# A preparation cut in four, a bias add on another engine, filler products and a new order in an eight-stage transformer kernel

## The diff under test

It has four parts. The step cw becomes four steps of the same instructions. The shared expert's first bias add, one VectorE instruction on 128x256 for each block, becomes two ScalarE activations on 128x128. At five places TensorE multiplies constants into a bank that is about to be written (`FILL`; the helper `keep_busy` was in the kernel and had nothing to do): 6 products before the first transposes of stage 0, 5 before one product of its first block, 3 before the last block's bias product in the router, 9 before the transposes of the first expert tile, 8 before the transposes of the last block of stage 7. The order strings of all four engines are new; of these only the lines of VectorE around v, and of TensorE around the first I of stage 7, are shown.

```diff
-    9: (("up", 1, "TV"), ("ga", 1, "TAV"), ("dn", 1, "TV"), ("gt", 1, "G"), ("cmb", 1, "V")),
+    9: (("up", 1, "TA"), ("ga", 1, "TAV"), ("dn", 1, "TV"), ("gt", 1, "G"), ("cmb", 1, "V")),
...
-    4: (("init", 1, "G"), ("cw", 1, "V")),
+    4: (("init", 1, "G"), ("cw", 4, "V")),
...
 ORDER = {
     "T": (
...
-        "EGooEsqqtGsqqtEsEtGsEtEGEEGCEEGCEEGCEEGCEEGCEEGCEEpGCEEpGEEGcdgGigjdgkdgjdmjdinkjdcpdjmginkgjdpppdpmpinikoIoIokjgcIm"
-        "jdngominkoIgminkgoIIminikogmjdkngjojdmcdinkjojgmdinkgjomdinikojgkmgndomcdinkjojgmdinkgjomdinikojgkmgndomcdinkjojDdEg"
+        "EGooEsqqtGsqqtEsEtGsEtEGEEGCEEGCEEGCEEGCEEGCEEGCEEpGCEEpGEEGcdgGigjdgkdgjdmjdinkjdcpdjgmpinkgjdpppdpmoinikojogkmdjgn"
+        "mdinkoIoIcmjginkgIojdminikojgkmjngomdinkdIodIcjgminkgIojmdinikojgkmgjnmdinkocdjogmdinkgjomdinikojgkmgjnmdinkoDcdEjog"
...
     "V": (
...
-        "AfBiiiheDfEFheGHfhefheiAfBiiiheDfEFheGHfMhNhiAOMMNNMOBNOMDvENMMOFOGNHNJaacMOOdNcadOcadccadccadcadcdaadccdaacdcdcaadc"
+        "AfBiiiheDfEFheGHfhefheiAfBiiiheDfEFheGHfhNhiAONNOBNODvEvFvGvHNJaaccNNOOddOaaccOddcaacdcadccadcadcdaadccdaacdcdcaadca"
...
-FILL = {}
+FILL = {(0, "xT", 0, 0): 6, (0, "mx", 0, 3): 5, (3, "acc", 15, 0): 3, (8, "tT", 0, 0): 9, (7, "hT", 15, 0): 8}
...
             def shared(step, b, c):
-                if step == "ga":
+                if step == "up":
+                    a.wait_ge(S["small_in"], small_all)
+                    a.wait_ge(*full(9, "u", b))
+                    if b >= 2:
+                        a.wait_ge(*full(9, "ga", b - 2))
+                        a.wait_ge(S["m_sg"], b - 1)
+                    p = bank(9, "u", b)
+                    for m_ in range(2):
+                        m = eng.activation(u9.uT[b % 2][:, m_], p[:, m_ * 128:(m_ + 1) * 128], ACT.Identity,
+                                           bias=bu[:, 0, 14 + m_:15 + m_])
+                    m.then_inc(freed(9, "u", b)[0], 1)
+                elif step == "ga":
                     a.wait_ge(S["small_in"], small_all)
                     a.wait_ge(*full(9, "ga", b))
                     if b >= 2:
@@ -1741,17 +1752,21 @@
 
 
                     v.wait_ge(*loaded(4))
-                    centre(w.wq.rearrange("p k n -> p (k n)"), 32)
-                    centre(w.wk, 16)
-                    centre(w.wd[:, 0:256], 16)
-                    centre(w.bqk, 32)
-                    v.settle()
-                    eng.tensor_tensor(w.wd[:, 0:256], w.wd[:, 0:256], w.wk, ALU.subtract)
-                    eng.tensor_tensor(w.wd[:, 256:512], w.wd[:, 256:512], w.wv, ALU.subtract)
-                    bv3 = w.bv.rearrange("p (h e) -> p h e", e=16)
-                    for k in range(2):
-                        m = eng.tensor_scalar(w.bvs[k], bv3, side[k], None, ALU.mult)
-                    m.then_inc(S["l2_cw"], 1)
+                    if c == 0:
+                        centre(w.wq.rearrange("p k n -> p (k n)"), 32)
+                    elif c == 1:
+                        centre(w.wk, 16)
+                        centre(w.wd[:, 0:256], 16)
+                    elif c == 2:
+                        centre(w.bqk, 32)
+                    else:
+                        v.settle()
+                        eng.tensor_tensor(w.wd[:, 0:256], w.wd[:, 0:256], w.wk, ALU.subtract)
+                        eng.tensor_tensor(w.wd[:, 256:512], w.wd[:, 256:512], w.wv, ALU.subtract)
+                        bv3 = w.bv.rearrange("p (h e) -> p h e", e=16)
+                        for k in range(2):
+                            m = eng.tensor_scalar(w.bvs[k], bv3, side[k], None, ALU.mult)
+                        m.then_inc(S["l2_cw"], 1)
                 elif step == "na":
                     v.wait_ge(S["l2_cw"], 1)
                     v.wait_ge(*full(4, "qk", b))
@@ -2141,15 +2156,7 @@
 
             def shared(step, b, c):
                 u = u9
-                if step == "up":
-                    v.wait_ge(S["small_in"], small_all)
-                    v.wait_ge(*full(9, "u", b))
-                    if b >= 2:
-                        v.wait_ge(*full(9, "ga", b - 2))
-                        v.wait_ge(S["m_sg"], b - 1)
-                    eng.tensor_tensor(u.uT[b % 2], bank(9, "u", b)[:, 0:256].rearrange("p (m n) -> p m n", m=2),
-                                      bc(bu[:, 0, 14:16], 2, [128, 2, 128]), ALU.add).then_inc(freed(9, "u", b)[0], 1)
-                elif step == "ga":
+                if step == "ga":
                     v.wait_ge(*freed(9, "u", b))
                     v.wait_ge(*freed(9, "ga", b))
                     eng.tensor_tensor(u.gT[b % 2], u.gT[b % 2], u.uT[b % 2], ALU.mult).then_inc(S["m_sg"], 1)
```

More of the change, by code:

```diff
@@ L73 @@
     "T": (
[L74 to L77, removed]
@@ L78 @@
-        "FFDFECNNFFNDcNPECNNFNPcNFFFFDNNFECNNPFFFDNNFECNNPFFFDNNFECFNPNFFDFECNNFFNPDNNFECNNPNFFFFDNNFECNNPFFFDNNFEkNNkPkFkFkF"
-        "kNNFkNPkNFlFlFlNNFlNPlNFlFlNlNdPeddeegdhgcehiigdheigdheigdhCeDigdhFeGiHgdheigcdheigdhCeDigdhFeGiHgdheigcdheigdhCeDig"
+        "cdcjjdgcdhcjghdhhhkhlghlnnnlhnnlnphknnhlcpnhlrgnhsldchljnnnnknnphjpldhlnnnlnglhnnnnhpckprhlsghlrdhslnnhcnnnljpknnnhl"
+        "dphljnnnlnglhnnnnphckprhlsghlrdhslnnhcnnnljpknnnhldphljnnnlnglhnnnnphckprhlsghlrdhslnnhcnnnljpknnnhldphljnnnlnglhnnn"
@@ new lines @@
+        "nphckprhlsghlrdhslnnhcnnnljpknnnhldphljnnnlnglhnnnnphckprhlsghlrdhslnnhcnnnljpknnnhldphljnnnlnglhnnnnhprkpshlgnhlrnn"
+        "lhsnlnhkpjnhnlnnhClnpDhlnrnnlspknnnCFplDlnnElnnnlnprnnspFFrEsFCFNDFECNNDFNEFFPCNDNNEFNFFFkNPCNDcNFEkNkFkPCcNNFFcDFEk"
+        "NNFCNFNDPEkNNFCNPNFFFFDNNFECNNPFFFDNNFECNNPFFFDNNFECNPNFFFDFECNNFNPNFFDFECNNFNPNFFDFECNNFNPNFFDFECNNFNPNFFDFEkNNFkNP"
+        "lNFFlNNFlNPlNFFlFlNNFlNPlNFFdNeNddeegPhgdheiigcdheigdheigdhCeDigdhFeGiHgdheigcdheigdhCeDigdhFeGiHgdheigcdheigdhCeDig"
@@ L80 @@
         "dhFeGiHgdheigcdheigdhCeDigdhFeGiHgdheigcdheigdhCeDigdhFeGiHgdheigcdheigdhCeDigdhFeGiHgdheigcdheigdhCeDigdhFeGiHgdhei"
         "gcdheigdhCeDigdhFeGiHgdheigcdheigdhCeDigdhFeGiHgdheigcdheigdhCeDigdhFeGiHgdheigcdheigdhCeDigdhFeGiHgdheigcdheigdhCeD"
-        "igdhFeGiHgdheigcdheigdhCeDigdhFeGiHgdheigdheigdhCeDigdhFeGiHgdheigdheigdhCeDigdhFeGiHgMhgNhiiOMMNNMONOCMDONMMOFNGNHO"
-        "HJObMbcbbdNcedbOcedbccdebcbcdebcbcdebcbdbecedbdececbddbceebcdcbdebcdbecedbdececbddbceebcdcbdebcdbecedbdececbddbceebc"
@@ L92 @@
-        "ojgmdinikogkjmgjnmdinkoDcdEjogmGidknHEojgmdinikogkjmgjnmoinkDoEEmGiDnkHEEomGiDnkoHEEmGDnHoEEGDHEEGHGH"),
+        "igdhFeGiHgdheigcdheigdhCeDigdhFeGiHgdheigdheigdhCeDigdhFeGiHgdheigdheigdhCeDigdhFeGiHgMhgNhiiOMMNNMONOCMDONMMNFGHHJO"
+        "NbbcbcbbddOeecOcbddbceebcdcbdebccdebcbcdebcbdbecedbdececbddbceebcdcbdebcdbecedbdececbddbceebcdcbdebcdbecedbdececbddb"
+        "ceebcdcbdebcdbecedbdececbddceecddeMeNdMdeNeOOMMNNMONOMONcMMidcNidNOOMONhOjjchljmdocomjoodcqqlimdoosmthooqjihjqlcjsmt"
+        "oomcjoohiljcmdoomcjdoolqqcmioomshoqdojthjcqdijlsqqmtjoomlqohomioomcjoohijqsdcjltmsjtoolmqqoomidcmoooohHqHHHHdcjiqjdl"
@@ new lines @@
+        "sqmthoosmtjoohidjqqljmdsmtoojoohiljmhocomCjqoodijlsqqmtjoomshCqljoomtoomCjhiljmCqjoomilqqCEoComEEECGoomsqqtooECGEECE"
+        "EGooEsqqtGsqqtEsEtGsEtEGEEGCEEGCEEGCEEGCEEGCEEGCEEpGCEEpGEEGcdgGigjdgkdgjdmjdinkjdcpdjgmpinkgjdpppdpmoinikojogkmdjgn"
+        "mdinkoIoIcmjginkgIojdminikojgkmjngomdinkdIodIcjgminkgIojmdinikojgkmgjnmdinkocdjogmdinkgjomdinikojgkmgjnmdinkoDcdEjog"
+        "mdinkgEojmdinikogcdkjmgjnmdinkojDoEGgmdinkHEojgmdinikogkjmgjnmdinkoDcdEjoGgmdinkHEojgmdinikogkjmgjnmdinkoDcdEjoGgmdi"
@@ L93 @@
+        "nkHEojgmdinikogkjmgjnmdinkoDcdEjoGgmdinkHEojgmdinikogkjmgjnmdinkoDcdEjoGgmdinkHEojgmdinikogkjmgjnmdinkoDcdEjoGgmdink"
+        "HEojgmdinikogkjmgjnmdinkoDcdEjoGgmdinkHEojgmdinikogkjmgjnmdinkoDcdEjoGgmdinkHEojgmdinikogkjmgjnmdinkoDcdEjoGgmdinkHE"
+        "ojgmdinikogkjmgjnmdinkoDcdEjoGgmdinkHEojgmdinikogkjmgjnmoinkDoEEGmDinkoHEEmGiDnkoHEEmGDnHoEEGDHEEGHGH"),
     "V": (
@@ L99 @@
-        "NMPNOOOOPefeefhafehbfhefheiAfBiiiheDfEFheGHfheafbheiAfBiiiheDfEFheGHfheafbheiAfBiiiheDfEFheGHfheafbheiAfBiiiheDfEFhe"
+        "qiisgiiiisiiqiiiiqABiisqABqGHqIqsJKsMNAMNMBONMGHAIOONJKMNOMNMBGHIAONMPaONObJiiiKMNOmMNOMNMBGHIAONPaObJKMNOMNMBGHIAPa"
+        "NMNbJKMOOBGHNOAOMNMNOOMNIJKMPaBGNOOMANMNMbHIPJKNMBGOOHNOOMNMIANMNJKMPBGHOOINOOMNMJKANMNMBGHPIOOJNKOOAMNMNMBGHINMPJKO"
+        "OAGNOOMNMNMHIJNKMOOPBAGNOOMNMNMHIJNKMOOPBAGNOOMNMNMHIJNKMOOPBGNOOMNMNMHIJNKMOOPGNOOMNMHNMIJPNKMOONOOMNMNMPNMOONOOMNM"
@@ L100 @@
+        "NMPNOOOeOfeeffPhhefabhefheiAfBiiiheDfEFheGHfheafbheiAfBiiiheDfEFheGHfheafbheiAfBiiiheDfEFheGHfheafbheiAfBiiiheDfEFhe"
         "GHfheafbheiAfBiiiheDfEFheGHfheafbheiAfBiiiheDfEFheGHfheafbheiAfBiiiheDfEFheGHfheafbheiAfBiiiheDfEFheGHfheafbheiAfBii"
         "iheDfEFheGHfheafbheiAfBiiiheDfEFheGHfheafbheiAfBiiiheDfEFheGHfheafbheiAfBiiiheDfEFheGHfhefheiAfBiiiheDfEFheGHfhefhei"
-        "AfBiiiheDfEFheGHfhefheiAfBiiiheDfEFheGHfMhNhiAOMMNNMOBNOMDvENMMOFOGNHNJaacMOOdNcadOcadccadccadcadcdaadccdaacdcdcaadc"
@@ L103 @@
[L103 to L110, removed]
@@ L111 @@
```

(39 more changed lines are left out.)

9 lines of the change are left out of this document (removed), and 2 rows, old and new, of the table TAKEN.

## The computation

```python
# second layer, feed-forward: 7 routed experts, two for each token, and one shared expert
gate = xt @ Wr + br
_, ids = top_k(gate + gate_bias, 2)
probs = softmax(gate at ids)
u = xt @ Wup[e] + bup[e];  g = silu(u @ Wgate[e] + bgate[e]) * u
out = sum over e of probs[e] * (g @ Wdown[e] + bdown[e])
su = xt @ Wsu + bsu
sg = silu(su @ Wsg + bsg) * su
out = out + sg @ Wsd + bsd

# third layer, attention: q and k of each head are normalized over 16 features
q = ln(x @ Wq + bq);  k = ln(y @ Wk + bk)
k_dca = ln(y_dca @ Wkv_dca + bkv_dca)      # the last 16 context rows

# fourth layer, feed-forward: weights and activations go through a block-wise 8-bit quantization
gate = quant(x) @ quant(gate_w).T;  up = quant(x) @ quant(up_w).T
out = quant(silu(gate) * up) @ quant(down_w).T
```

## The kernel as it stood

| what | value |
|---|---|
| time, median of 3 | 2307.42 us |
| the profiled execution's own time | 2310.2 us |
| span of the profiled execution | 2308.4 us |
| TensorE (PE) busy | 2156.4 us, 93% |
| VectorE (DVE) busy | 1724.3 us, 75% |
| ScalarE (ACT) busy | 1345.9 us, 58% |
| GpSimd (POOL) busy | 449.3 us, 19% |
| mean granted TensorE clock | 0.977 |
| chain that ended last, by engine | PE 58%, DVE 18%, ACT 8%, issue 3% |

### Its profile

The page is one execution under the profiler, slowest core; times in us unless marked ns, Lnnn a source line. Parts: engine busy times, 40 slices in busy tenths (PEclk is TensorE's granted clock), DMA queues, the critical chain, the costliest instruction groups (busy, mean ns, idle before and its releaser), DMA issues.

```text
span 2308.4 us, 46090 instructions
## 1 busy us (share of the span) xinstructions
PE 2156.4 (93%) x17062; PEld 1684.7 (73%) x17062; DVE 1724.3 (75%) x4863; ACT 1345.9 (58%) x3317; POOL 449.3 (19%) x514
## 2 busy tenths in 40 slices
PE   6999888989999999998999999998799999999997
PEld 4667887888888888877987878885565656666665
DVE  7897999997367777665467887888857667676677
ACT  4677878778544444434633436446576676676652
POOL 3220010000011111021147661012222122112200
PEclk9999999999999999998998999999899999999999
DMA  9300300000300000012211100311000000000000
GB/s 329 105 2 2 115 2 2 2 2 1 103 18 10 10 15 10 10 37 71 84 53 33 51 2 2 108 33 45 1 1 1 5 3 3 6 3 3 3 5 12
DMA packets 53560, 75.29 MB, mean 33 GB/s; under 512 B 4983, under 2 KB 46089, under 8 KB 52441
## 3 DMA queue, kind: packets, MB, share of 16 engines
q1 hardware_dynamic: 48440, 58.96, 7.8%
q0 software_dynamic: 4896, 13.38, 1.8%
HBM read 45.58 MB, written 26.74 MB: 31 GB/s over the span
## 4 chain that ended last, share of the span: by engine, by line
PE 58%; DVE 18%; ACT 8%; issue 3%; POOL 1%; DMA 0%; SPq 0%; DVEq 0%; ACTq 0%; POOLq 0%
PE pb L1067 5%; PE pb L1039 4%; ACT workA L1577 3%; PE pb L916 3%; PE pb L1177 3%; PE pb L1047 3%; PE pb L1249 2%; PE pb L1059 2%; PE pb L1288 2%; PE pb L1271 2%; PE pb L1241 2%; PE pb L1272 2%; PE pb L1211 2%; PE pb L1011 2%; PE pb L1230 2%
## 5 line engine op out<-in xcount | busy, mean ns | idle before, releaser
L2356 POOL TENSOR_TENSOR sm<-sm,neghalf 128x1 f32<-128x1 f32 x128 | 75.0, 586 | 866.7 <-DVE sm L1656 866.6
L1447 ACT ACTIVATE workA<-workA 128x128 f32<-128x128 f32 x256 | 99.5, 390 | 166.9 <-DVE workA L1972 166.9
L1420 ACT ACTIVATE areaB<-i128h,workB 128x128 f16<-128x128 f16 x512 | 156.3, 392 | 13.7 <-DVE workB L1925 13.3
L916 PE MATMUL pb<-workA 32*128 32x128 f16 (+2 forms) x2048 | 123.3, 256 | 16.0 <-DVE workA L1800 7.4
L1377 ACT ACTIVATE areaA<-pb 128x512 f32<-128x512 f32 x192 | 105.5, 599 | 52.4 <-PE pb L916 38.1
L995 PE MATMUL pb<-areaB 128*128 128x128 f32 x1024 | 129.7, 285 | 1.1 <-ACT workB L1410 1.1
L916 PEld LDWEIGHTS pb<-workA 32*128 32x128 f16 (+2 forms) x2048 | 93.0, 144 | 51.0 <-issue 28.5
L995 PEld LDWEIGHTS pb<-areaB 128*128 128x128 f32 x1024 | 124.3, 200 | 1.9 <-ACT workB L1410 1.2
L1039 PE MATMUL pb<-xT,areaA 128*128 128x128 f32 x1024 | 124.7, 275 | 0.0
L1067 PE MATMUL pb<-areaA,workA 128*128 128x256 f32 x512 | 124.2, 386 | 0.6 <-DVE workA L1984 0.6
L1249 PE MATMUL pb<-areaA,workA 128*128 128x256 f32 x512 | 123.2, 383 | 1.0 <-DVE x L1671 0.8
...
## 6 DMA issues: line engine op xcount, KB each, us to landing
...
```

The lines of the kernel that those rows point to most:

```text
L916: m = eng.matmul(p[i][:, j * 128:(j + 1) * 128], one, two, start=True, stop=True)
L1420: m = eng.activation(u.far[:, g], i128h[:, :], ACT.Square, bias=u.at[b % 2][:, 8 * c + g:8 * c + g + 1])
L1447: m = eng.activation(u.P[i][:, h], u.P[i][:, h], ACT.Exp, accum_out=u.den[i][:, h:h + 1], bias=u.nm[i][:, h:h + 1])
```

## A guess before measuring

The prediction took the kernel as bound by TensorE nearly everywhere, the change acting where TensorE waits. Its terms, 5, 3, 1 to 2, 5 and 2 us, were summed to 16 us, giving 2291 us, range 2277 to 2302 us.

## On the chip

Change in run time: -1.0%.

The changed kernel takes 2285.16 us, the median of four runs (2282.47 to 2287.18); the kernel before took 2306.99 us beside it. The ratio is 0.990, with a 95% interval of 0.9881 to 0.992: about 22 us, or 1.0%, faster. The profiled execution has a span of 2283.4 us, 25.0 us less than before.

What follows compares the result with a forecast made beforehand.

Steps and rivals of the forecast that it cites:

- The sum of 16 us: Whole kernel: the gains counted at the router-to-tiles passage, for fillers, around last-stage quantization and elsewhere, together 16 us.
- everything outside the hand-over, the last stages and the fillers at the start and in the last block: The remaining places in the kernel, counted as "elsewhere": a gain of 2 us.
- The hand-over from the router to the tiles: Last router block to first expert tile: cutting the 6.8 us preparation brings rank, scatter and first tile about 5 us earlier.
- VectorE's time between the two router steps: Last router block: VectorE has about 8.7 us between the steps where it had 13.6, an estimate.
- The clock term: Around the router-to-tiles passage: twelve filler products hold TensorE's clock; about 4 us to be had, 3 counted.
- The last block: End of the kernel, clock 0.76 over 8 us: fillers there and at the start give 1 to 2 us together.
- The weight quantization of the last stage: Last stage, TensorE idle 4.5 of 20 us at clock 0.70: spreading the quantization, with its neighbours, gains 5 us.
- The way to the other side: Last two stages: VectorE late, quantized weights after TensorE wants them; ends at 2316 us; slower by over 0.3%: chance 0.06.

## Afterwards

### Why the prediction was right, and where it was wrong

The prediction was 2291 us, in a range of 2277 to 2302 us, with faster as the likeliest; the kernel took 2285.16 us. The direction and the range held. The sum of 16 us was 6 us short: its largest term was missing, and one of 5 us had the wrong sign. That the total still fell inside the range is partly luck.

**The main cause of the gain is the new order of the first two stages.** With that order alone, and nothing else of the change, the second attention's first block ended at 631.3 us instead of 644.3 us: 13.0 us earlier, out of 25.0 us by which the traced spans differ. By whole times the order alone gained 8 us (4 to 13), of the 22 us of the whole change; a later stretch that scatters from trace to trace was at its longest there. Of the 13.0 us, 10.8 come in the last blocks of the first feed-forward part (116.9 us before, 106.1 us with the new order alone), 7.4 of them as busy time of TensorE (111.6 and 104.2 us). There the new order does two things at once. It takes six of the eight products that merge the second attention's query and key weights out of that end and puts them among the earlier blocks, where TensorE has idle time (busy for 259 of 292 us before) and they lengthen nothing at the places that it chose (292.0 us before, 292.4 us after). And it brings the other steps into an order in which VectorE and ScalarE keep up once the products are gone. Neither does it alone, as far as it was tried: the six products moved early in the kernel before shortened the end by 1.1 us, since TensorE then waited 5.9 us for VectorE, and lengthened the stretch ahead of it by 3.1 us; all eight put back into the changed kernel made the end 119.6 us. Which of the other steps matter was not taken apart. The prediction had counted 2 us for everything outside the hand-over, the last stages and the fillers at the start and in the last block. That step failed: it looked only where TensorE was made to wait, among the parts that the change names, and put the order of the first two stages at next to nothing, where work was moved out of a stretch in which TensorE was busy for 112 of 117 us into the one ahead of it, in which it had idle time.

**The hand-over from the router to the tiles was right in its total and in its main cause, and wrong on the fillers.** The prediction said that the preparation of the third attention's weights, 6.8 us in one piece between the two halves of the last router block, delays the rank, the scatter and the first tile by about 5 us, and that fillers would give 3 us more through the clock. The stretch from the second attention's last output to the first tile's last product went from 46.5 to 40.1 us, and counted on to the shared expert's last product from 192.4 to 183.7 us, 8.7 us less. With the four parts in a row again the two took 43.9 and 187.7 us, and the rank started 26.1 us behind the last output of the second attention, against 21.9 us in the change and 26.6 us before. VectorE's time between the two router steps, forecast to fall from 13.6 to 8.7 us, became 8.9 us. So cutting the piece moved the rank by 4.2 us and is worth about 4 us (3.8 us at the first tile; 2.6 us against the slowest trace with the new order there, 41.3 us). The clock term was too large because the fillers are not free: without them the stretch took 40.8 us, so they give at most 0.7 us there and not 3. They do save 2.5 us between the first transposes of the rows and the first tile's end (11.1 us without, 8.6 us with), but the rank starts 0.8 us later with them, and they outlast the wait for the rows by 1.0 us. The other 4 us or so of the 8.7 go with the shared expert's steps placed elsewhere and its bias add on ScalarE; neither was run alone.

**The last block was right in its cause and counted too small.** The prediction gave 1 to 2 us to fillers at the start and in the last block together, by the clock of 0.76 over the last 8 us. The last block alone became 2.6 us shorter (14.6 to 12.0 us), at a clock of 1.00, and without the fillers its 16 product records took 5.61 instead of 3.69 us. The Trainium skill, "TensorE: Matmul & The Clock Gate", Part 1, says that a clock gate runs TensorE at 1.2 or 2.4 GHz by how busy it has been; here the trace agrees: after the wait of 3.79 us the transposes and products took 1.8 and 1.5 times as long (1.97 and 5.61 us) as after the same wait filled (1.09 and 3.69 us). The start's fillers stay open: against 176.9 us without them, three traces show a gain of some 4 us and two, both from another chip than the trace without them, a loss of 2.5 us. By whole times, not taken side by side, the kernel without any filler was some 9 us slower than the changed one.

**The weight quantization of the last stage was wrong.** The prediction counted 5 us, because TensorE was idle for 4.5 of 20 us there at a clock of 0.70, and the new order spreads the pieces. The stretch from the end of the third feed-forward part to block 4 of the last attention (counted from 0) took 220.6 and 221.7 us in three traces with the old order and 222.3 to 224.2 us in six with the new one: it costs some 2 us. The wait for quantized weights did go, 10.6 us of it, but VectorE then came later with the last attention's probabilities, for which TensorE now waits 10.2 us where it waited 2.7, and for 3.3 us it waits for ScalarE at the scores. The prediction took the freed wait for a gain and left out what else VectorE has to do there.

The way to the other side that was named was that VectorE would be late in the last two stages and quantized weights with it. VectorE is late there, but with the attention and not with the weights, and the loss is 2 us where 25 us were feared.
